# One TensorE-bound kernel, reordered: two attention layers on one Trainium2 core

### Which function is being tuned?

```python
x = x + _L0_xattn_ref(_layernorm(x), ctx_1024, itok, Wq, Wkv, Wo)   # 16 heads of 32; keys itok - 0..3
x = x + _L0_ffn_ref(_layernorm(x), rhs)                             # rows and columns quantised to int8
x = x + _L1_xattn_ref(_layernorm(x), ctx_1024, ctx_1024, in_proj, bias, out_w, out_b)
x = x + _L1_ffn_ref(_layernorm(x), w_switch, b_switch, w1, b1, w2, b2)  # top 1 of 8, capacity 256, two layers
```

### What does the change do?

It reorders instructions on every engine, and moves the banks that some of them use.

- Opening: the four x transposes of group 0 get four banks and stand together behind the first key block, the other key blocks behind them, the first value projection behind the first query block. The part of the key sets that needs no x (set shapes) runs ahead of the x statistics, and the first inverse root on GpSimd behind the constants.
- Groups: row scores and row maxima of block 0 come earlier, the second int8 transpose and product later, the quantising of the second half behind the second exponentials. The high parts and remainders of the normalised output are split two and two. The x statistics and norms come later where there is no routing. The store and broadcast of the reciprocals come ahead of the x loads where there is no routing.
- Banks: in the last key block heads 0 and 1 (not 2 and 3) use the two borrowed banks; the routing's logits use another bank, and the placing of tokens is split in two.

The diff, cut to its core:

```diff
@@ -215,16 +215,19 @@
             return (o_bank, pv_bank if s < LAST - 2 else q_bank)[j % 2]
         def log_bank(s):
-            return q_bank if s in (LAST - 2, LAST) else pv_bank
+            return o_bank if s < LAST - 2 else pv_bank if s == LAST - 1 else q_bank
         def counts(s):
             return log_bank(s)[:, 2 * NSUB * E:(3 * NSUB + 1) * E]
+        def x_bank(s, j):
+            return (st_bank[0], st_bank[1], q_bank, sum_bank)[j] if s == 0 else st_bank[X_BANK[j]]
+
         z_bank = (pv_bank, o_bank)
         f_bank = (st_bank[0], st_bank[1], q_bank, o_bank)
         def r_bank(m, j):
-            return (st_bank[j], (st_bank[2], st_bank[3], pv_bank, q_bank)[j])[m == KC - 1]
+            return (st_bank[j], (pv_bank, q_bank, st_bank[2], st_bank[3])[j])[m == KC - 1]
         ld_w = {n: sem("ld_" + n) for n in
                 ("ctx", "wk0", "wv0", "wk1", "wv1", "wq0", "wo0", "wq1", "wo1", "rhs", "small", "bv", "bo")}
...
@@ -409,6 +412,9 @@
             for i in range(-2, NS - 1):
                 F, X, O, TT = i + 1, i + 2, i - 1, i - 2
+                inverse_first = real(O) and not (real(TT) and layer(TT) == 1)
+                if inverse_first:
+                    inverse_rows(O)
                 if X > 1 and real(X):
                     for j in range(NSUB):
                         sp.wait_ge(xT_done, NSUB * (X - 1) + j + 1)
@@ -430,7 +436,7 @@
                     load(w_stage, chunked(wo1), ld_w["wo1"])
                     sp.wait_ge(slot_zero, 16 * E * RT)
                     load(bo_sb, bo1.to_broadcast([P, D]), ld_w["bo"])
-                if real(O):
+                if real(O) and not inverse_first:
                     inverse_rows(O)
                 if i == 1:
                     sp.wait_ge(v_done, 2 * B)
...
@@ -536,7 +542,6 @@
                     allow_small_or_imprecise_dtypes=True).then_inc(consts_ready, 1)
             g_.memset(wsw_sb[:, :, :], 0.0).then_inc(consts_ready, 1)
             g_.memset(bsw_sb[:, :], 0.0).then_inc(consts_ready, 1)
-            x_root(0)
             def tail_root(s, h):
                 inverse_root(t_var_eps[:, 2 * h:2 * h + 2], t_mean_var[:, 2 * h:2 * h + 2, 1],
@@ -555,6 +560,7 @@
                                           pattern=[[0, KC], [0, 1]], channel_multiplier=1))
             step(g_.tensor_copy(kaux[:, :, :], picks))
             g_.memset(negm[:, :, :, :], 0.0).then_inc(consts_ready, 1)
+            x_root(0)
             sets(0)
             g_.memset(magic[:, 0:1], MAGIC)
             g_.memset(magic[:, 1:2], -MAGIC)
...
@@ -620,13 +626,10 @@
                     for j in range(NSUB):
                         bias_xb(O, j)
                 if int8_tail:
-                    add_residual(TT, 0)
-                    add_residual(TT, 1)
+                    for j in range(NSUB):
+                        add_residual(TT, j)
                 if real(X) and X > 0:
                     x_root(X)
-                if int8_tail:
-                    add_residual(TT, 2)
-                    add_residual(TT, 3)
                 if real(F) and layer(F) == 0:
                     ln_columns(F)
                 if F == NSUP:
...
@@ -802,14 +805,10 @@
             for j in range(NSUB):
                 x_norm(0, j)
             wq_high(0)
-            k_high(0, 0)
-            k_high(0, 1)
-            x_high(0, 0)
-            x_high(0, 1)
-            k_high(0, 2)
-            k_high(0, 3)
-            x_high(0, 2)
-            x_high(0, 3)
+            for j in range(NSUB):
+                x_high(0, j)
+            for m in range(KC):
+                k_high(0, m)
             act.wait_ge(ld_w["small"], 16 * len(SMALL))
             act.wait_ge(bias_scaled, 1)
...
@@ -825,23 +824,24 @@
                     if route_tail:
                         route_copy(TT, 0)
                         route_copy(TT, 1)
+                    if i == NSUP + 1:
+                        wo_high(1)
                     if tt:
                         tail_norm(TT, 2)
                         tail_norm(TT, 3)
                     if fr:
                         q_high(F, 0)
-                    if int8_tail:
-                        quantise(TT, 1)
                     if i == 0:
                         k_high(1, 0)
                         wo_high(0)
                     if mid:
                         c_copy(i, 0)
-                    if mid:
                         exps(i, 1)
                     if i == 0:
                         k_high(1, 1)
+                    if int8_tail:
+                        quantise(TT, 1)
                     if route_tail:
                         route_copy(TT, 2)
                         route_copy(TT, 3)
@@ -849,17 +849,17 @@
                         q_high(F, 1)
                     if route_tail:
                         logits_bias(TT)
+                    if oo:
+                        c_high(O, 0)
+                        c_high(O, 1)
                     if int8_tail:
                         z_copy(TT, 1)
-                    if i == NSUP + 1:
-                        wo_high(1)
                     if oo:
-                        for m in range(KC):
-                            c_high(O, m)
+                        c_high(O, 2)
+                        c_high(O, 3)
                     if mid:
                         c_copy(i, 1)
-                    if mid:
                         exps(i, 2)
                     if route_tail:
                         choice_exp(TT)
@@ -867,16 +867,21 @@
                         k_high(1, 2)
                     if fr:
                         q_high(F, 2)
-                    if xx:
+                    if xx and route_tail:
                         for j in range(NSUB):
                             x_norm(X, j)
                     if mid:
                         c_copy(i, 2)
-                    if mid:
                         exps(i, 3)
+                    if xx and not route_tail:
+                        x_norm(X, 0)
+                        x_norm(X, 1)
                     if fr:
                         q_high(F, 3)
+                    if xx and not route_tail:
+                        x_norm(X, 2)
+                        x_norm(X, 3)
                     if i == NSUP - 2:
                         wq_high(1)
                     if i == 0:
...
@@ -1249,6 +1258,15 @@
                                 route[:, :].unsqueeze(2).to_broadcast([P, NSUB, E]), ALU.is_equal)\
                     .then_inc(r_hot, 1)
+            def place_counts(s):
+
+                n = s - NSUP
+                dve.wait_ge(r_cum, n + 1)
+                link(v.tensor_tensor(place[:, :, :], counts(s)[:, 0:NSUB * E].rearrange("p (j e) -> p j e", e=E),
+                                     carry[:, :].unsqueeze(1).to_broadcast([P, NSUB, E]), ALU.add))
+                link(v.tensor_tensor(carry[:, :], counts(s)[:, NSUB * E:(NSUB + 1) * E], carry[:, :], ALU.add))
+                dve.sem_inc(r_place, 1)
+
             def place_tokens(s):
                 n = s - NSUP
@@ -1257,11 +1275,6 @@
                 link(v.reciprocal(pmax[:, :], psum_e[:, :]))
                 link(v.reciprocal(psum_e[:, :], pmax[:, :]))
                 link(v.tensor_tensor(scale_t[:, :], pmax[:, :], psum_e[:, :], ALU.mult))
-                dve.wait_ge(r_cum, n + 1)
-                link(v.tensor_tensor(place[:, :, :], counts(s)[:, 0:NSUB * E].rearrange("p (j e) -> p j e", e=E),
-                                     carry[:, :].unsqueeze(1).to_broadcast([P, NSUB, E]), ALU.add))
-                link(v.tensor_tensor(carry[:, :], counts(s)[:, NSUB * E:(NSUB + 1) * E], carry[:, :], ALU.add))
-                dve.sem_inc(r_place, 1)
                 link(v.tensor_tensor(place[:, :, :], place[:, :, :], onehot[:, :, :], ALU.mult))
                 link(v.tensor_reduce(pos[:, :], place[:, :, :], AX.X, ALU.add))
                 mark(v.tensor_scalar(full[:, :], pos[:, :], CAP + 0.5, float(NOWHERE), ALU.is_gt, ALU.mult))
...
@@ -1277,24 +1290,20 @@
                 v.scalar_tensor_tensor(xn_of(s)[:, j, :], xn_of(s)[:, j, :], scale_t[:, j:j + 1], xs_of(s)[:, j, 0:D],
                                        ALU.mult, ALU.add).then_inc(r_plain, 1)
+            dve.wait_ge(consts_ready, 2)
+            set_shapes()
             x_stat(0)
-            dve.wait_ge(consts_ready, 2)
             v.tensor_copy(identb[:, :], ident[:, :]).then_inc(dve_consts, 1)
             x_shifts(0)
             key_sets()
             wq_low(0)
-            k_low(0, 0)
-            k_low(0, 1)
-            x_low(0, 0)
-            x_low(0, 1)
-            k_low(0, 2)
-            k_low(0, 3)
-            x_low(0, 2)
-            x_low(0, 3)
+            for j in range(NSUB):
+                x_low(0, j)
+            for m in range(KC):
+                k_low(0, m)
             dve.wait_ge(ld_w["small"], 16 * len(SMALL))
             v.tensor_scalar(bq_sb[:, :], bq_sb[:, :], SCALE, 0.0, ALU.mult, ALU.add).then_inc(bias_scaled, 1)
             last_key()
```

(117 more changed lines are left out.)

### What did one profiled run look like?

One profiled execution on the slowest core, in us unless ns is written; L12 is line 12 of the kernel. 1 busy time (PEld: TensorE's weight loads), 2 busy tenths in 40 slices (PEclk: granted clock), 3 DMA queues, 4 the chain that ended last, 5 costly groups with the idle time before them and its releaser, 6 DMA issues.

```text
span 1277.2 us, 23477 instructions
## 1 busy us (share of the span) xinstructions
PE 1161.1 (91%) x8856; PEld 856.5 (67%) x8856; DVE 905.8 (71%) x1548; ACT 681.1 (53%) x1037; POOL 310.1 (24%) x329
## 2 busy tenths in 40 slices
PE   5888999899999999899999998862999999999996
PEld 4654656556556566566666565441899999999995
DVE  6556987587787788978888877574566666665662
ACT  3353476465665765754654553532555556465561
POOL 6321242423511211421331321233011110210120
PEclk9899899899999999999999999985899999999998
DMA  7213144253342442232352232266638647745810
GB/s 256 93 34 109 28 120 146 67 150 106 96 142 71 130 109 75 78 99 96 85 155 81 80 108 77 60 222 219 233 107 303 222 146 273 269 154 218 304 38 17
DMA packets 84861, 171.64 MB, mean 134 GB/s; under 512 B 9219, under 2 KB 9859, under 8 KB 82720
## 3 DMA queue, kind: packets, MB, share of 16 engines
q1 hardware_dynamic: 80928, 162.20, 39.9%
q0 software_dynamic: 3840, 8.18, 1.7%
HBM read 140.64 MB, written 34.18 MB: 137 GB/s over the span
## 4 chain that ended last, share of the span: by engine, by line
PE 54%; DVE 25%; DMA 7%; issue 6%; POOL 3%; ACT 3%; SPq 2%; POOLq 0%; ACTq 0%; DVEq 0%
PE bank L296 14%; PE bank L298 14%; PE bank L297 14%; DVE negm L1101 8%; DMA c_full<-inv_scratch 3%; PE bank L1641 3%; DVE c_full L1165 3%; DMA inv_scratch<-inv 2%; DVE inv L1157 2%; SPq L324 2%; DVE xs L1188 2%; PE bank L1671 1%; PE bank L1675 1%; DMA slots_scratch<-xs,slot 1%; POOL t_rstd L523 1%
## 5 line engine op out<-in xcount | busy, mean ns | idle before, releaser
L694 ACT ACTIVATE probs<-bank 128x512 f32<-128x512 f32 x256 | 132.0, 601 | 93.7 <-PE bank L1648 93.4
L1101 DVE TENSOR_REDUCE negm<-bank 128x4 f32<-128x512 f32 x256 | 158.5, 683 | 0.6 <-PE bank L1604 0.6
L296 PE MATMUL bank<-tT_hi,w_hi 128*128 128x256 f32 x512 | 145.9, 285 | 2.0 <-DVE tT_lo L1460 2.0
L297 PE MATMUL bank<-tT_lo,w_hi 128*128 128x256 f32 x512 | 145.9, 285 | 0.0
L298 PE MATMUL bank<-tT_hi,w_lo 128*128 128x256 f32 x512 | 145.9, 285 | 0.0
L296 PE MATMUL bank<-xT_hi,wq_hi 128*128 128x512 f32 x256 | 110.2, 431 | 6.1 <-DVE qT_lo L1144 3.0
L1454 DVE TENSOR_TENSOR w_lo<-w_raw,w_hi 128x2048 fp32r<-128x2048 f32 x32 | 73.3, 2291 | 55.2 <-ACT w_hi L949 55.2
L949 ACT ACTIVATE w_hi<-w_raw 128x2048 fp32r<-128x2048 f32 x32 | 61.2, 1914 | 86.5 <-PE bank L298 84.2
L297 PE MATMUL bank<-xT_lo,wq_hi 128*128 128x512 f32 x256 | 102.0, 399 | 0.0
L298 PE MATMUL bank<-xT_hi,wq_lo 128*128 128x512 f32 x256 | 102.0, 398 | 0.0
L296 PEld LDWEIGHTS bank<-tT_hi,w_hi 128*128 128x128 f32 x512 | 99.2, 194 | 3.5 <-issue 2.3
(11 more groups left out here) (239 smaller groups left out, 2687.7 us busy)
## 6 DMA issues: line engine op xcount, KB each, us to landing
w_raw<-in_w SPq DMA_DIRECT2D x64, 1024.0 KB, 11.1
c_full<-inv_scratch SPq DMA_DIRECT2D x60, 256.0 KB, 4.7
xa<-in_x SPq DMA_DIRECT2D x32, 256.0 KB, 4.2
xb<-in_x SPq DMA_DIRECT2D x32, 256.0 KB, 2.9
x_scratch<-xs SPq DMA_DIRECT2D x32, 256.0 KB, 2.7
xa<-x_scratch SPq DMA_DIRECT2D x32, 256.0 KB, 4.1
xb<-x_scratch SPq DMA_DIRECT2D x32, 256.0 KB, 2.9
out<-xn SPq DMA_DIRECT2D x28, 256.0 KB
```

Of the source, the lines that this page charges most:

```text
L296: nc.tensor.matmul(out, a_hi, b_hi, start=start, stop=False)
L297: nc.tensor.matmul(out, a_hi, b_lo, start=False, stop=False)
L694: a.activation(probs[:, g, :], st_bank[g][:, :], ACT.Exp).then_inc(exp_done, 1)
L1101: v.tensor_reduce(negm[:, :, g, m], r_bank(m, g)[:, :].rearrange("p (j k) -> p j k", j=NSUB), AX.X, ALU.max, negate=True).then_inc(max_don ...
```

### How fast was the old version?

| what | value |
|---|---|
| time, median of 3 runs | 1275.35 us (1269.49 to 1279.62) |
| the profiled execution: its time, its span | 1278.93 us, 1277.2 us |
| TensorE (PE) busy | 1161.1 us, 91% of the span |
| VectorE (DVE) busy | 905.8 us, 71% |
| ScalarE (ACT) busy | 681.1 us, 53% |
| GpSimd (POOL) busy | 310.1 us, 24% |
| chain that ended last, by engine | PE 54%, DVE 25%, DMA 7%, issue 6% |

### What was predicted before the run?

TensorE was taken to set the pace through both attention layers, with some 52.5 us idle to win. The terms 11 + 4 + 2 - 7 + 2.5 = 12.5 us off 1275.35 gave 1263 us, range 1246 to 1279.

### Did it help?

Run time went down by 1.3%.

| | before | after |
|---|---|---|
| median time | 1277.07 us (1269.49 to 1279.62, 4 runs) | 1259.26 us (1257.85 to 1260.5, 4 runs) |
| profiled execution: its time, its span | 1278.93, 1277.2 us | 1257.85, 1256.1 us |
| TensorE busy | 1161.1 us | 1148.5 us |
| from the first scores of group 0 to those of group 15 | 745.04 us | 724.12 us |

The ratio is 0.987, 95% interval [0.9825, 0.9915]: faster by 1.3%, some 16.6 us. The two profiled executions lie 21.1 us apart, of which 20.9 us fall between the first scores of group 0 and those of group 15.

The account below looks back on a forecast made before the run.

Parts of the forecast that it names:

- The stretch can win only its idle time, some 52.5 us: Both attention layers, 36 to 830 us: TensorE is busy 741.46 of 794 us, so reordering can win only some 52.5 us idle.
- 11 us off the wait of the scores for maxima: Score matmuls wait 20.5 us in 18 waits for the next group's row maxima; earlier maxima take 11 us off.
- 4 us from the banks of the last key block: Last key block: products with the values wait for one maximum instead of three, saving 4 of 6.9 us.
- 2 of 4.4 us of the int8 products: Int8 products wait 4.4 us for row maxima; moved behind the scores, they lose perhaps 2 us of it.
- 7 us given back to new waits: New waits elsewhere, x loads behind the reciprocals and a softer route order, give back about 7 us.
- 2.5 us in the opening: Opening: value projection fills the 1.50 us query-remainder wait, and two x transposes no longer wait; about 2.5 us won.
- The way to the other side: X loads wait for reciprocals; x statistics hold VectorE 2 us in some 13 groups: 26 us added, 1289 us; slower by over 1%: 0.10.

### Why was the prediction right, and where its sum was not?

**The main cause.** Two reorderings make the kernel faster by 1.3%, and alone on the old kernel they give all of it as far as the intervals can tell (ratio 0.9866 [0.9833, 0.9898] against 0.987 [0.9825, 0.9915]). First, SyncE now issues the store and broadcast of the softmax reciprocals ahead of a 1 MB load of weights in iteration 3; moving only the weight loads behind them took 7.5 us off. Second, in the five iterations with routing VectorE makes the row maxima ahead of the query remainder and of the placing of tokens, and TensorE the row scores ahead of the logits; this order alone took 11.7 us off.

In iteration 3 the stall of TensorE cost twice, the idle time and the matmuls behind it at a lower granted clock: of its 6.9 us, 3.1 are idle and 3.8 busy time, and the clock, 0.938 before and 1.00 after, accounts for up to 3.4 of these (the missing share times 55.3 us). In the routing iterations the order took 5.3 us of idle time off where the clock was 1.00 both times (236.6 us for the five with the weights alone moved, 231.4 with the order as well). Against the old kernel's own trace it took 9.9 us off the five, 6.4 idle and 3.5 busy, since in two of the five the clock there was 0.96. That this dip comes of the waits is not shown: two other kernels with the old order stayed at 1.00 in their traces. The last 2 of the 11.7 us lie within its interval.

**The forecast held**: 1263 us in a range of 1246 to 1279, measured 1259.26 us; its largest chance, 0.46, was on faster by over 1%, and it was 1.3%. It named the earlier row maxima, one of the two causes. That the sum came so near owes something to luck, since its terms fared less well:

- *The stretch can win only its idle time, some 52.5 us.* This step failed. Of the 20.9 us won between groups 0 and 15 in the two traces, 9.1 us are idle and 11.8 us are busy time of TensorE. At most 5.7 us of the busy time is the clock, by the estimate from its means of 0.9809 and 0.9883; the rest is unexplained. In iteration 3 alone the busy time fell from 50.64 to 46.86 us. A mean clock of 0.98 over the whole stretch hides dips to 0.56 behind single stalls.
- *11 us off the wait of the scores for maxima.* The mechanism was right, the size was not: this wait fell by 5.6 us, from 20.5 to 14.9. The longest of the 18, 6.51 us in iteration 1, turned into a wait of 4.53 us of the x transposes for the same maxima, and the iteration won 1.4 us. What counts is the routing iterations, where waits of the scores and values for maxima fell from 10.4 to 2.5 us in four of the five groups (2.3 us of waits of the routing's transposes came in).
- *4 us from the banks of the last key block.* The step was that the products with the values, waiting for one maximum instead of three, save 4 of 6.9 us. Wrong: with the two borrowed banks put back to the last two heads the kernel took 1257.54 us, no more than the full change. The values' wait came back (7.2 us against 0.6), and other waits shrank by 7.7 us, likely since VectorE has the same work to do before TensorE's next steps.
- *2 of 4.4 us of the int8 products.* All 4.4 us went, and for another reason than the one given (products moved behind the scores): with those left in place and only the weight loads moved, iteration 3 took 48.8 us. The 4.04 us stall was the queue in iteration 3: the remainder that released it stood behind the scaling, which waited 5.56 us for the reciprocals. The forecast named the broadcast that queues behind the x loads, counted it into the maxima, and missed the 1 MB weight load 0.43 us ahead of the store, which made iteration 3 long: 55.3 us against 48.4 and 49.4 us of its neighbours.
- *7 us given back to new waits.* Mis-sized: the waits that came in are 12.5 us, x transposes 6.9 us more, routing transposes 2.7, int8 transposes 2.9. Most of them stand where an old wait stood, so they are no loss by themselves: with the two banks put back the 5.6 us of the routing and int8 transposes were gone and the values waited again, and 4.5 us of the x transposes stand where the scores waited 6.5 us.
- *2.5 us in the opening* (the value projection moved into a wait for the query remainder; the two waits that it names, 1.50 and 0.41 us, come to 1.9). It was 1.0 us: from the arrival of the first key weights to the first scores 44.2 us before and 43.2 us after. The second query block did start 2.5 us sooner by that count (17.3 against 19.8 us behind the arrival). Then the x transposes of group 1 waited 2.4 us for ScalarE's norms, where before they waited 1.2 us for maxima; the norms had waited 3.6 us for VectorE's shifts, which the change put behind row maxima. The term left out this hand-over at the end of the opening.
- *The way to the other side* (x loads behind the reciprocals hold up VectorE, 26 us) didn't come: the groups 4 to 9 took 293.8 us against 294.9.

**The clock.** In the trace of before the granted clock is 1.00 in 227 to 230.5 us, most of which TensorE sat idle (4.04 us up to 231.44 us), 0.56 in 230 to 235 us and 0.50 in 235 to 237.4 us, the lower of the two levels of 1.2 and 2.4 GHz. The two other traced kernels in which TensorE stalled in that iteration had a lower clock there too (0.97 over the group): the one with only the routing order changed, with 4.40 us of idle time, and the new kernel with the weight loads ahead again, with 2.35 us. The five in which no wait there was over 0.7 us stayed at 1.00. The Trainium skill, page "TensorE: Matmul & The Clock Gate", section "Part 1: The HAM clock gate", says that the clock gate is set by how busy the engine has recently been, and that it has two levels. The trace agrees on the levels: the same passes of the scores follow each other at 0.23 us at the higher clock, and at 0.42 us just behind the stall.

**The queue.** In the trace of before the 32 KB store of the reciprocals stood 6.6 us between its issue and the next issue that waits for it, behind 1 MB of weights, 1 MB of x rows and 256 KB of `in_seg`; with only the weights put behind it, it was 4.1 us, and with all of these behind it 1.2 us. The Trainium skill, page "DMA: Bandwidth & Descriptors", section "Queues, rings and completion order", says that one issuing engine's transfers are taken up in order on each DMA engine. The three waits agree with that.

### What carries over to other kernels?

Compare the length of one iteration with its neighbours before sizing a new order: one that is 6 us longer than the next can have a cause of its own, here a large load issued just ahead of a small transfer that the critical chain waits for. Issue the small one first. (Length alone doesn't tell: iteration 1 was as long, 56.3 us, and still took 55.0 us after the change.) Count a stall of the engine that sets the pace with the slower matmuls behind it, and don't credit one wait twice: a wait for work that a later instruction needs as well can come back there, as the 4 us for the banks did.

### What was not expected of the hardware?

- A lower clock came behind short waits in some executions: in the kernel before, waits of 0.30 and 0.80 us at 573.7 and 576.4 us were followed by a granted clock of 0.79 in 576 to 584 us, while the next group, with waits of 0.30 and 1.47 us at the same places, stayed at 1.00. With the new order no routing group of five profiled executions dipped; with the old one two of five groups did in one execution and none in the two others, so such waits did not bring a dip each time, and what decides it is not shown.
- With the old order of the maxima put back the spread of ten executions was 14.9 us (1260.02 to 1274.88), and 7.1 us in ten of the old kernel with only the weight loads moved; in the five kernels with the new order it was 2.6 to 4.7 us, in four executions each. Fewer executions alone make a spread smaller, so this is a hint and no more.
